# Rounding of the phase by ScalarE into a buffer of its own, difference by VectorE in one fused operation

### What does this kernel compute?

```python
def attn(x):                      # x is layer-normalised already
    key, value, query = x @ Wk.T + bk, x @ Wv.T + bv, x @ Wq.T + bq
    key_phase = tanh(key @ Wkp.T + bkp) * phase_scale
    query_phase = tanh(query @ Wqp.T + bqp) * phase_scale
    br, bi = value * cos(key_phase), value * sin(key_phase)
    # cumulative sums over chunks of 64 rows
    retrieved = cumsum(br) * cos(query_phase) + cumsum(bi) * sin(query_phase)
    return x + layernorm(retrieved / sqrt(1024), g, b) @ Wo.T + bo

def ffn(x):                       # per 128 rows: 2 of 64 experts, 1024x1024 each
    e1, e2 = ids(sign bits of mean(rows) @ hyperplanes, and with the weakest bit flipped)
    return 0.5 * (rows @ expert[e1] + rows @ expert[e2])

xn = layernorm(x)                 # x: (8, 4096, 1024) float32
out = x + attn(xn) * silu(ffn(xn))
```

### What was edited?

ScalarE adds the large constant to the scaled phase, with an Identity activation over 1,024 columns, and writes the sum to a new buffer kk. VectorE subtracts the constant and the phase in one scalar_tensor_tensor operation. The other lines declare the buffer, a column that holds the constant, and a semaphore.

```diff
+        kk = sb("kk", [128, D], F32)
...
+        magic = sb("magic", [128, 1], F32)
...
+        a_k = sem("a_k")
...
+                if n < NSTEP:
+
+                    if n > 0:
+                        s.wait_ge(v_r, n)
+                    s.wait_ge(a_u, 2 * n + 2)
+                    s.activation(out=kk[:], in_=u_b, func=AF.Identity,
+                                 bias=magic[:]).then_inc(a_k, 1)
 
                 c = chunk_of_stats(n + 1)
...
-            v.memset(halfpi[:], math.pi / 2).then_inc(v_const, 1)
+            own.inc(v.memset(halfpi[:], math.pi / 2))
+            v.memset(magic[:], MAGIC).then_inc(v_const, 1)
...
-                    v.wait_ge(a_u, 2 * n + 2)
+                    v.wait_ge(a_k, n + 1)
                     if n > 0:
                         v.wait_ge(v_ret, n)
-                    own.inc(v.tensor_scalar(out=w1, in0=u_b, scalar1=MAGIC, scalar2=MAGIC,
-                                            op0=ALU.add, op1=ALU.subtract))
-                    own.wait()
-                    own.tell(v.tensor_tensor(out=w1, in0=w1, in1=u_b, op=ALU.subtract),
+                    own.tell(v.scalar_tensor_tensor(out=w1, in0=kk[:], scalar=MAGIC, in1=u_b,
+                                                    op0=ALU.subtract, op1=ALU.subtract),
                              v_r, n + 1)
```

### What did one profiled run look like?

How to read it: one execution, slowest core, us unless ns; L and a number is a source line. 1 busy time by engine, 2 the same in 40 slices (tenths; PEclk the granted TensorE clock), 3 DMA queues, 4 the chain that set the end, 5 groups by cost and what they waited for, 6 DMA issues and landing times.

```text
span 1206.6 us, 18473 instructions; the slowest of 8 cores (1200.1 to 1206.6 us)
## 1 busy us (share of the span) xinstructions
PE 878.2 (73%) x5736; PEld 555.6 (46%) x5736; DVE 860.2 (71%) x1332; ACT 557.0 (46%) x1329; POOL 259.0 (21%) x269
## 2 busy tenths in 40 slices
PE   0416398687777887777777778778787887878785
PEld 0202146454554555545454555555454554555441
DVE  1204716887878787888878787878787878787774
ACT  0100016655555555545465554555555555555430
POOL 1100001031222222222222231313131322232120
PEclk9967698899999898989899998989899989999897
DMA  9990094079899989898989898989989897979995
GB/s 159 247 173 0 9 193 79 1 118 182 150 181 163 171 156 182 152 168 159 182 150 180 161 178 151 178 162 179 171 154 189 156 180 137 185 137 172 180 172 115
DMA packets 35231, 184.29 MB, mean 153 GB/s; under 512 B 4288, under 2 KB 4416, under 8 KB 17856
## 3 DMA queue, kind: packets, MB, share of 16 engines
q0 software_dynamic: 19440, 144.71, 73.6%
q1 hardware_dynamic: 15696, 38.42, 9.8%
HBM read 311.04 MB, written 16.78 MB: 272 GB/s over the span
## 4 chain that ended last, share of the span: by engine, by line
DVE 42%; PE 24%; ACT 13%; issue 10%; DMA 5%; another core or an unknown queue 2%; DVEq 1%; ACTq 0%; SPq 0%; POOL 0%; POOLq 0%
PE O_ps L482 8%; DVE work L807 7%; PE K_ps L447 6%; ACT work L539 5%; ACT work L547 4%; DVE yb L841 4%; DVE work L804 4%; DVE yb L835 4%; DVE work L785 4%; ACT xnT L504 3%; DMA bo_b<-bo 3%; DVE yb L846 2%; PE Q_ps L447 2%; DMA ew<-ew,idx 2%; DVE yb L851 2%
## 5 line engine op out<-in xcount | busy, mean ns | idle before, releaser
L467 PE MATMUL E_ps<-ew,xnT 128*128 128x512 bf16 x1024 | 234.5, 382 | 6.9 <-DMA ew<-ew,idx 6.8
L305 POOL DMA_INDIRECT ew<-ew,idx x128 | 193.2, 1509 | 201.0 <-DVE wo_sb L749 86.3
L482 PE MATMUL O_ps<-wo_sb,retT 128*128 128x512 bf16 x512 | 151.8, 450 | 96.9 <-DVE yb L841 96.9
L539 ACT ACTIVATE work<-K_ps,bcol 128x256 f32<-128x256 f32 x128 | 53.7, 471 | 223.5 <-PE K_ps L447 223.1
L467 PEld LDWEIGHTS E_ps<-ew,xnT 128*128 128x128 bf16 x1024 | 100.2, 98 | 116.8 <-issue 11.2
L785 DVE TENSOR_TENSOR_SCAN work<-mask,work 128x1024 f32<-128x1024 bf16 x64 | 146.8, 2293 | 6.9 <-DVE work L777 0.5
L447 PE MATMUL Q_ps<-xnT,wcq_sb 128*128 128x256 bf16 x1024 | 141.2, 298 | 0.0
L273 POOL TENSOR_TENSOR ptmp<-mv,epsc 128x1 f32<-128x1 f32 x32 | 10.4, 326 | 607.0 <-DVE mv L584 607.0
L482 PEld LDWEIGHTS O_ps<-wo_sb,retT 128*128 128x128 bf16 x512 | 53.3, 112 | 183.1 <-issue 150.5
L447 PE MATMUL K_ps<-xnT,wck_sb 128*128 128x256 bf16 x1024 | 134.4, 289 | 0.0
L566 ACT ACTIVATE work<-work 128x1024 f32<-128x1024 f32 x64 | 67.6, 1057 | 134.7 <-DVE work L807 134.7
(11 more groups left out here) (116 smaller groups left out, 1027.0 us busy)
## 6 DMA issues: line engine op xcount, KB each, us to landing
xb<-x SPq DMA_DIRECT2D x32, 512.0 KB, 20.5
out<-yb SPq DMA_DIRECT2D x64, 256.0 KB, 11.9
ew<-wkp POOLq DMA_DIRECT2D x2, 1024.0 KB, 15.3
wcq_sb<-wk POOLq DMA_DIRECT2D x1, 2048.0 KB, 30.7
ew<-wo SPq DMA_DIRECT2D x4, 512.0 KB, 34.6
xb<-wo SPq DMA_DIRECT2D x4, 512.0 KB, 38.6
ew<-wqp POOLq DMA_DIRECT2D x2, 1024.0 KB, 18.3
work<-wq POOLq DMA_DIRECT2D x1, 2048.0 KB, 35.5
```

Of the source, the lines that this page charges most:

```text
L305: g.indirect_dma_start(out=ew[k][:], out_offset=None, in_=ew_h, in_offset=IndirectOffsetOnAxis(idx[:, i % 16:i % 16 + 1], 0), element_offs ...
L467: i = t.matmul(E_ps[:, :], xnT_of(hc // 4, j, h), ew[q][:, j * 512:(j + 1) * 512], start=(ex == 0 and j == 0), stop=(ex == 1 and j == NJ - 1))
L482: i = t.matmul(O_ps[:, :], retT[(hc // 4) % 2][:, f * ROWS + h * 128: f * ROWS + (h + 1) * 128], W["wo"][:, f * D + k * 512:f * D + (k + 1 ...
L539: i = s.activation(out=u_b[:, w * 512 + f * ROWS:w * 512 + (f + 1) * ROWS], in_=bank[:, f * ROWS:(f + 1) * ROWS], func=AF.Tanh, bias=bcol[ ...
```

### How long did it take before?

| what | value |
|---|---|
| time, median of 3 runs | 1214.55 us (1213.82 to 1241.39) |
| time of the profiled execution | 1208.26 us |
| its span on the slowest core | 1206.6 us |
| TensorE (PE) busy | 878.2 us (73%) |
| VectorE (DVE) busy | 860.2 us (71%) |
| ScalarE (ACT) busy | 557.0 us (46%) |
| GpSimd (POOL) busy | 259.0 us (21%) |
| chain that ended last, by engine | DVE 42%, PE 24%, ACT 13%, issue 10%, DMA 5% |

### What happened to the run time?

Slower: a run takes 0.93% more time than it did.

| | before | after |
|---|---|---|
| time, median | 1211.91 us (10 runs) | 1224.43 us (10 runs) |
| ratio, 95% interval | 1 | 1.0093 (1.0067 to 1.0119) |
| span of the profiled run, slowest core | 1206.6 us | 1223.7 us |
| span, fastest to slowest of 8 cores | 1200.1 to 1206.6 us | 1204.8 to 1223.7 us |
| DVE busy | 860.2 us | 815.6 us |

By the ratio the kernel is 0.93% slower, 11.3 us on 1211.9. One of the ten executions of each kernel took 1241 us in a slower state of the chip, and the ratio leaves it out. In the profiled run core 7 is alone at 1223.7 us, the next is at 1215.0; the mean of the eight spans went from 1203.8 to 1212.4 us, by 8.5 us.

What follows compares the result with a forecast made beforehand. Steps were taken as bound by ScalarE's scaled phase (44 of 64) or VectorE (20). A loss of 18.5 us less a gain of 14.6 us gave +3.9 us, less a little: 1217 us expected, range 1202 to 1233 us.

Steps and rivals of the forecast that it cites:

- the 3.9 us of its sum: Whole kernel: 18.5 us lost in 44 steps less 14.6 us gained in 20, less a little for steps with short idle time.
- 18.5 us of loss in 44 steps: Steps where VectorE idles before the rounding until ScalarE has scaled the phase: each grows by 0.42 us.
- 14.6 us of gain in 20 steps: Steps where VectorE itself is the limit: ScalarE's new pass hides and each step gains 0.73 us.
- the rounding and the subtraction together sit on the path: VectorE loses 0.69 us of rounding, about 0.10 of waiting and 1.23 of subtraction; a late phase holds everything behind it.
- 0.42 us more on the path: Steps where the phase comes last: 1.15 us of new ScalarE pass and waiting, less 0.73 us saved on VectorE.
- the 1.06 us of the Abs pass: ScalarE's new pass of 1,024 columns, ahead of the difference: about 1.06 us, plus 0.09 us of waiting.
- the count: Of 64 steps, 44 have VectorE waiting for the scaled phase and 20 have VectorE itself as the limit.
- The phase's lead over retT: Step at 717 us: phase ready at 716.02 us, retT written at 717.14; the new pass would end at 717.17, just with retT.
- The way to a slower end that the forecast named: Slack of the 20 steps mostly smaller than seen, new pass waited for in all 64: 27 us, 1241 us.
- an estimate of 1.29 us: VectorE's fused pass over 1,024 columns, estimated from 0.75 us fused against 0.69 us plain on 512 columns.

### Why was the prediction right?

The main cause of the measured outcome is that VectorE, which needs the scaled phase to go on, now waits for ScalarE to round it first. With both halves of the change made but VectorE not waiting for the rounded phase, and so working on a constant in its place, the kernel took 1162.4 us; with the wait 1224.4 us. The ratios to the kernel before, 0.9615 and 1.0093, put the wait at 58 us. VectorE's fused operation gives back 46 us: alone it took the kernel to 1162.8 us, ratio 0.9622. ScalarE's added 73 us of work, made alone, left it at 1208.7 us, ratio 0.9995. What was measured, 0.93% or 11.3 us, is what the wait leaves over after the gain. On the slowest cores VectorE stood idle ahead of the fused pass for 87.2 us without that wait and for 160.7 us with it (140 to 148 us on the other seven).

The forecast, 1217 us within 1202 to 1233, held the time, and its width did much of that: the loss came out near three times the 3.9 us of its sum. That sum was 18.5 us of loss in 44 steps where the scaled phase comes last, less 14.6 us of gain in 20 steps where VectorE comes last. Put in another order it is 44 waits of 1.15 us, 50.6 us, against 64 savings of 0.73 us, 46.7 us. The runs gave 58 and 46 us, so the saving was right and the wait too small. Point by point:

- That the rounding and the subtraction together sit on the path was right. It is shown by the run of the fused operation alone, where 46 us left the kernel.
- Where the phase comes last, the forecast put 0.42 us more on the path: a new ScalarE pass less what VectorE saves. From the end of scaling to the end of the difference the kernel before takes 2.19 us (0.17 of waiting, 0.69, 0.10, 1.23), the one after 2.64 us (0.09 of waiting, 1.15, 0.18, 1.22): 0.45 us. Two errors nearly cancel: ScalarE's pass takes 1.15 us, not the 1.06 us of the Abs pass that it was taken from, and the fused pass 1.23 us, not 1.29.
- The step that was mis-sized is the count. The forecast took the 44 steps in which VectorE waited in the kernel before, and 20 in which it didn't, to be the same after. In the trace after, 56 steps wait on the slowest core and 51 to 54 on the others. The room for hiding is the phase's lead over retT, the sum that VectorE writes just before the difference. Where the lead was 1.13 us, VectorE started 0.29 us after retT instead of 0.11, and where the two came together the pass showed whole. So the term of 14.6 us, 20 steps of 0.73 us, was too large: on the slowest core only 8 steps are left that don't wait.
- The phase's lead over retT is not fixed. The forecast's sum took it as fixed, from one step seen, and nowhere tied it to TensorE's clock. In one step of the kernel after, at a granted clock of 1.00, the output projection and key matmuls took 3.6 us and all but 0.29 us of the pass was hidden; in the same step of another tile, at a granted clock of 0.89, they took 5.3 us, the phase came 0.20 us after retT and 1.61 us were waited for. A tile lasts 61.5 us where two of its four steps hide most of the pass (clock 0.97) and about 65 us where none does (0.90). The kernel before has 62.4 and 63.8 us.
- The way to a slower end that the forecast named, that the pass is waited for in every step, is what happens in most of the slow tiles. Of the 13 tiles from the third to the fifteenth the slowest core has 10 of over 62 us, the fastest 5, and the metric takes the slowest core. The forecast worked with one core's trace and had no term for this: the mean of the eight spans grew by 8.5 us, the slowest span by 17.1 us.

By the Trainium skill, "ScalarE: Activation LUTs", section "What ACT_TABLE_LOAD costs", an activation whose bias is a per-partition pointer takes about 280 ns + 0.833 ns a column, and each pointer operand adds about 93 ns. The trace agrees: at 1,024 columns that is an estimate of 1133 ns with the pointer and 1039 ns without, against 1149 ns for the new pass, which has the constant as a pointer bias, and 1057 ns for Abs, which has none. This is the 0.09 us by which the new pass was longer than the Abs pass.

What stays open is why a core has more of the slow tiles than another. That a late phase leaves TensorE idle longer, so that the clock falls and the next phase is late again, fits the rows, but matmuls put into TensorE's idle time raised the mean clock only from 0.91 to 0.94 and did not show it.

### What carries over to other kernels?

Moving work from a busy engine to an idle one pays by where it lands: 73 us of work on ScalarE cost nothing beside the path and 58 us in it. Before moving a step onto another engine, compare its length with how long its input is ready before the waiting engine would get to it, step by step. Don't take one lead seen for all of them: here it was 1.13 us in a step at full clock and below zero in the same step of another tile where the clock had fallen. A cheap test is to make both halves without the wait between them; its distance from the real change is the price of the handover.

### What did the runs show of the hardware?

- The fused VectorE pass of two float32 operands took 1226 ns at 1,024 columns, the same as the plain subtraction (1225 ns). At 512 columns the form with a per-partition scalar had taken 751 ns against 692 ns, which had led to an estimate of 1.29 us. That form does take this long: 1284 ns at 1,024 columns, in the folding of the weights at the start. The fused pass here has a constant as its scalar.
- Extra matmuls, 1,072 of them, in TensorE's waits took the mean granted clock of the kernel before from 0.91 to 0.94 and left its time as it was (ratio 0.9991).
- Like idle times before like matmuls, 2.99 and 3.00 us, were followed once by a stretch at 1.2 GHz and once by 2.4 GHz throughout: the output projection and key matmuls behind them took 5.3 and 3.6 us.
